# A graph network's node phases: padded to 128 rows with paired transposes, the first LayerNorm in five groups, and an earlier read at the end

### What is the reference?

```python
def _L0_gnn_ref(z, attn_l, attn_r, src, dst):
    el = z @ attn_l
    er = z @ attn_r
    e = jax.nn.leaky_relu(el[src] + er[dst], negative_slope=0.2)
    m = jax.ops.segment_max(e, dst, num_segments=n)
    ex = jnp.exp(e - m[dst])
    den = jax.ops.segment_sum(ex, dst, num_segments=n)
    rst = jax.ops.segment_sum(z[src] * (ex / den[dst])[:, None], dst, num_segments=n)
    return jax.nn.elu(rst)

def _L1_gnn_ref(x, edge_index, edge_attr, msg_w, msg_b, upd_w, upd_b):
    for l in range(3):
        m_in = jnp.concatenate([x[dst], x[src], edge_attr], axis=1)
        m = jax.nn.relu(m_in @ msg_w[l] + msg_b[l])
        agg = jax.ops.segment_sum(m, dst, num_segments=n)
        x = jax.nn.relu(jnp.concatenate([x, agg], axis=1) @ upd_w[l] + upd_b[l])
    return x

x = _layernorm(x + _L0_gnn_ref(x, L0_gnn_attn_l, L0_gnn_attn_r, src, dst), axis=-1)
x = _layernorm(x + _L1_gnn_ref(x, edge_index, edge_attr_16, ...), axis=-1)
```

### What does the change do?

The weights of a node phase are padded with zeros to 128 rows (message) and 128 columns (update), and the lower half of `x_t_raw` is cleared, so that these matmuls use all 128 rows or columns. A transpose takes two blocks at once (128 columns of 128 rows), two transposes for a unit instead of four, and ScalarE copies the result out in two copies of 64 partitions. The ratio, the ELU and the first LayerNorm are cut into five groups of 20 blocks, which VectorE and ScalarE interleave with the units of the first node phase; the minimum of the ELU and the squares go to ScalarE, and the preparation of the edge weights (`weights`) goes behind the groups. x1 is stored in five pieces, and at the end it is read when the last window has been copied from the buffer that it overwrites, not after the last accumulation. The squares of the second LayerNorm go to ScalarE as well. The lines removed around `layernorm` are those shown above and are left out here.

```diff
-        w_ij_sb = sb("w_ij_sb", [D, 2 * D])
+        z_raw = sb("z_raw", [PART, GU * GB * D])
...
-        w_u_sb = sb("w_u_sb", [PART, D])
+        w_u_sb = sb("w_u_sb", [PART, 2 * D])
...
-        bulk_a = shared[:, 0:NB * D].rearrange("p (b d) -> p b d", d=D)
-        bulk_b = p3_raw[:, 0:NB * D].rearrange("p (b d) -> p b d", d=D)
+        y_g = [shared[:, (3 + k) * n_st:(4 + k) * n_st].rearrange("p (b d) -> p b d", d=D) for k in range(3)]
+        z_g = [a.rearrange("p (b d) -> p b d", d=D) for a in (z_raw[:, :], rows_raw[:, 0:n_st])]
         rows = rows_raw[:, 0:2 * K * D].rearrange("p (b t d) -> p b t d", b=2, t=K)
-        x_t = x_t_raw[0:D, :].rearrange("p (u n) -> p u n", u=GU)
+        x_t2 = x_t_raw[:, :].rearrange("p (u n) -> p u n", u=GU)
+        x_t = x_t2[0:D]
...
-        xe = xs_t[:, 0:NB * (D + 2)].rearrange("p (b d) -> p b d", d=D + 2)
+        XE = NBP * PART - NB * (D + 2)
+        xe = xs_t[:, XE:NBP * PART].rearrange("p (b d) -> p b d", d=D + 2)
...
-            sp.wait_ge(s_x1, 1)
-            sp.dma_start(x1_dram, agg_raw[:, 0:NB * D]).then_inc(s_x1d, 16)
...
-                    sp.wait_ge(s_acc, LAYERS * TILES)
+                    sp.wait_ge(s_hot, LAYERS * (TILES + H))
                     sp.dma_start(p3_raw[:, 0:NB * D], x1_dram).then_inc(s_x1d, 16)
...
-                iterations(sp, GI, store_q)
+                if isinstance(n, int) and n == 0:
+                    for i in range(GI):
+                        lo, hi = i * n_st, min((i + 1) * n_st, NB * D)
+                        sp.wait_ge(s_x1, i + 1)
+                        sp.dma_start(x1_dram[:, lo:hi], agg_raw[:, lo:hi]).then_inc(s_x1d, 16)
+                        store_q(i, False)
+                else:
+                    iterations(sp, GI, store_q)
...
-                if isinstance(n, int) and n == 0:
-                    pool.wait_ge(s_x1d, 16)
+                fresh = isinstance(n, int) and n == 0
+                if fresh:
+                    for b in range(2):
+                        pool.wait_ge(s_eout[b], 16 * ITERS)
+                    nc.gpsimd.memset(x_t_raw[D:PART, :], 0.0).then_inc(s_under, 1)
+                    pool.wait_ge(s_under, 1)
 
                 def group(i, first):
                     g5 = held(pool, (n * GI + i) * GU)
+                    if fresh:
+                        pool.wait_ge(s_x1d, held(pool, i * 16 + 16))
+                        hold_waits(pool, s_past[0])
...
-            def root(n):
-                act.wait_ge(s_ln, n)
-                nc.scalar.activation(stat[:, 2, 0:NB], stat[:, 1, 0:NB], ACT.Sqrt, bias=eps[:, :],
-                                     scale=1.0 / D).then_inc(s_lna, 1)
-
-            act.wait_ge(s_ln, 5)
-            nc.scalar.activation(bulk_b, bulk_b, ACT.Exp).then_inc(s_lna, 1)
-            root(12)
+            def blocks_of(i):
+                return min(GU * GB, NB - i * GU * GB)
+
+            def exp_group(i):
+                e = z_g[i % 2][:, 0:blocks_of(i), :]
+                act.wait_ge(s_r, i + 1)
+                if i >= 2:
+                    act.wait_ge(s_x1, i - 1)
+                nc.scalar.activation(e, y_g[i % 3][:, 0:blocks_of(i), :], ACT.Relu, scale=-1.0).then_inc(s_neg, 1)
+                act.wait_ge(s_neg, i + 1)
+                nc.scalar.activation(e, e, ACT.Exp, scale=-1.0).then_inc(s_exp, 1)
+
+            def square_group(i):
+                act.wait_ge(s_y, i + 1)
+                nc.scalar.activation(z_g[i % 2][:, 0:blocks_of(i), :], y_g[i % 3][:, 0:blocks_of(i), :], ACT.Square
+                                     ).then_inc(s_sq, 1)
+
+            def root_group(i):
+                act.wait_ge(s_var, i + 1)
+                nc.scalar.activation(stat[:, 2, i * GU * GB:i * GU * GB + blocks_of(i)],
+                                     stat[:, 1, i * GU * GB:i * GU * GB + blocks_of(i)], ACT.Sqrt,
+                                     bias=eps[:, :], scale=1.0 / D).then_inc(s_dev, 1)
 
             def norm_root(i):
-                act.wait_ge(s_nm, held(act, i * N_NM) + 5)
+                nb = GU * GB
+                act.wait_ge(s_nm, held(act, i * N_NM) + 3)
+                y = p3_raw[:, ds(i * (nb * D), nb * D)]
+                nc.scalar.activation(shared[:, n_st:2 * n_st], y, ACT.Square).then_inc(s_nma, 1)
+                act.wait_ge(s_nm, held(act, i * N_NM) + 4)
...
                 def turned(i, first, g5, u):
                     act.wait_ge(s_tr, g5 + (u + 1))
-                    t = ps[0:D, u % 2, :]
                     if fresh:
                         if not first:
                             act.wait_ge(s_keep, g5 + (u + 1 - GU))
-                        nc.scalar.copy(x_t[:, u, :], t).then_inc(s_rl, 1)
+                        dest = x_t[:, u, :]
                     else:
                         hold_waits(act, s_past[3])
-                        nc.scalar.copy(xs_t[D:2 * D, ds((i * GU + u) * (GB * PART), GB * PART)], t
-                                       ).then_inc(s_ca, 1)
+                        dest = xs_t[D:2 * D, ds((i * GU + u) * (GB * PART), GB * PART)]
+                    dest = dest.rearrange("p (k j n) -> p k j n", j=2, n=PART)
+                    for j in range(2):
+                        last = nc.scalar.copy(dest[:, :, j, :], ps[j * D:(j + 1) * D, u % 2, 0:2 * PART].rearrange(
+                            "p (k n) -> p k n", n=PART))
+                    last.then_inc(s_rl if fresh else s_ca, 1)
...
-                iterations(act, GI, group)
+                if fresh:
+                    exp_group(0)
+                    for i in range(GI):
+                        square_group(i)
+                        if i > 0:
+                            root_group(i - 1)
+                        if i < GI - 1:
+                            exp_group(i + 1)
+                        if i > 0:
+                            group(i - 1, i == 1)
+                    root_group(GI - 1)
+                    group(GI - 1, False)
+                else:
+                    iterations(act, GI, group)
...
-                    for k in range(GB):
-                        last = nc.tensor.transpose(ps[0:D, u % 2, k * PART:(k + 1) * PART],
-                                                   stage[:, u, k, :], ident[:, :])
+                    for k in range(GB // 2):
+                        last = nc.tensor.transpose(ps[:, u % 2, k * PART:(k + 1) * PART],
+                                                   stage[:, u, 2 * k:2 * k + 2, :].rearrange("p b d -> p (b d)"),
+                                                   ident[:, :])
...
-                    nc.tensor.matmul(ps[0:D, 2 + u % 2, :], w_u_sb[:, :],
+                    nc.tensor.matmul(ps[:, 2 + u % 2, :], w_u_sb[:, :],
...
-                                                x_t[:, u, k * PART:(k + 1) * PART], w_ij_sb[:, :],
+                                                x_t2[:, u, k * PART:(k + 1) * PART], w_ij_sb[:, :],
...
+            def span(i):
+                return i * GU * GB, min((i + 1) * GU * GB, NB)
+
+            def ratio(i):
+                lo, hi = span(i)
+                y = y_g[i % 3][:, 0:hi - lo, :]
+                ln.link(v.tensor_tensor(agg0[:, lo:hi, :], agg0[:, lo:hi, :], agg1[:, lo:hi, :], ALU.add))
+                ln.link(v.tensor_scalar(stat[:, 0, lo:hi], agg0[:, lo:hi, 0], 1e-30, None, ALU.max))
+                ln.link(v.reciprocal(stat[:, 1, lo:hi], stat[:, 0, lo:hi]))
+                v.tensor_tensor(y, agg0[:, lo:hi, 1:D + 1],
+                                stat[:, 1, lo:hi].unsqueeze(2).to_broadcast([PART, hi - lo, D]), ALU.mult
+                                ).then_inc(s_r, 1)
+                dve.wait_ge(s_r, i + 1)
+
+            def centre(i):
+                lo, hi = span(i)
+                y, e = y_g[i % 3][:, 0:hi - lo, :], z_g[i % 2][:, 0:hi - lo, :]
+                dve.wait_ge(s_exp, i + 1)
+                ln.link(v.scalar_tensor_tensor(y, y, 0.0, xn[:, lo:hi, :], ALU.max, ALU.add))
+                ln.link(v.scalar_tensor_tensor(y, e, -1.0, y, ALU.add, ALU.add))
+                ln.link(v.tensor_reduce(stat[:, 0, lo:hi], y, AX.X, ALU.add))
+                ln.link(v.tensor_scalar(stat[:, 0, lo:hi], stat[:, 0, lo:hi], 1.0 / D, None, ALU.mult))
+                v.tensor_tensor(y, y, stat[:, 0, lo:hi].unsqueeze(2).to_broadcast([PART, hi - lo, D]), ALU.subtract
+                                ).then_inc(s_y, 1)
+
+            def scale(i):
+                lo, hi = span(i)
+                dve.wait_ge(s_sq, i + 1)
+                v.tensor_reduce(stat[:, 1, lo:hi], z_g[i % 2][:, 0:hi - lo, :], AX.X, ALU.add).then_inc(s_var, 1)
+                dve.wait_ge(s_dev, i + 1)
+                ln.link(v.reciprocal(stat[:, 3, lo:hi], stat[:, 2, lo:hi]))
+                v.tensor_tensor(agg[:, lo:hi, :], y_g[i % 3][:, 0:hi - lo, :],
+                                stat[:, 3, lo:hi].unsqueeze(2).to_broadcast([PART, hi - lo, D]), ALU.mult
+                                ).then_inc(s_x1, 1)
```

(68 more changed lines are left out.)

### Where does the old version spend its time?

One profiled execution on the slowest core, in us unless ns is written; L12 is line 12 of the kernel. 1 busy time (PEld: TensorE's weight loads), 2 busy tenths in 40 slices (PEclk: granted clock), 3 DMA queues, 4 the chain that ended last, 5 costly groups with the idle time before them and its releaser, 6 DMA issues.

```text
span 8828.6 us, 336332 instructions
## 1 busy us (share of the span) xinstructions
PE 5202.2 (59%) x103650; PEld 4735.1 (54%) x103650; DVE 6363.1 (72%) x24712; ACT 3156.4 (36%) x7461; POOL 6339.7 (72%) x6735
## 2 busy tenths in 40 slices
PE   3555555555566666666666666666666566666666
PEld 2444444444465565565655565655555555555554
DVE  7777778777777677777766777767766777677666
ACT  3444444444233333333333333333333333333333
POOL 5777777776377777777757777777766777777773
PEclk8666666666588888888888888888888888888887
DMA  4222222221111111111111111111111111111111
GB/s 70 43 43 44 44 44 43 44 43 39 43 38 38 38 38 38 39 38 38 37 38 38 39 38 38 38 38 39 38 34 41 39 38 38 38 38 38 38 39 47
DMA packets 442151, 355.86 MB, mean 40 GB/s; under 512 B 262171, under 2 KB 320521, under 8 KB 441003
## 3 DMA queue, kind: packets, MB, share of 16 engines
q0 software_dynamic: 210496, 217.67, 12.3%
q1 hardware_dynamic: 166491, 67.24, 3.1%
q10 hardware_dynamic: 64272, 63.32, 2.7%
HBM read 307.70 MB, written 40.00 MB: 39 GB/s over the span
## 4 chain that ended last, share of the span: by engine, by line
POOL 63%; issue 24%; DVE 4%; DMA 3%; PE 3%; ACTq 1%; POOLq 1%; DVEq 0%; ACT 0%; SPq 0%
POOL rows_raw L479 63%; DMA rows_raw<-x_ext,idx 2%; PE ps L869 1%; DVE shared L1060 1%; PE ps L855 1%; PE ps L842 1%; DVE ps L1054 1%; ACTq L1417 1%; DMA idx<-in_src_cols 1%; DMA rows_raw<-q_table,idx 1%; PE ps L772 0%; DVE shared L1038 0%; DVE p_raw L1049 0%; DVEq L1417 0%; POOLq L328 0%
## 5 line engine op out<-in xcount | busy, mean ns | idle before, releaser
L479 POOL DMA_INDIRECT rows_raw<-q_table,idx x4914 | 4666.8, 950 | 1529.3 <-issue 1495.0
L954 PE MATMUL ps<-w_e,edge_f 128*128 128x64 bf16 x14976 | 1462.0, 214 | 2243.5 <-ACT hot_t L716 2003.1
L1324 DVE TENSOR_TENSOR agg_raw<-agg_raw,ps 128x128 f32 x4992 | 1399.7, 280 | 1156.1 <-PE ps L917 597.3
L954 PEld LDWEIGHTS ps<-w_e,edge_f 128*128 128x128 bf16 x14976 | 929.6, 111 | 2347.3 <-ACT hot_t L716 2098.6
L479 POOL DMA_INDIRECT rows_raw<-x_ext,idx x1664 | 1587.7, 954 | 586.7 <-issue 532.2
L958 PE MATMUL ps<-shared,hot_t 128*128 128x64 bf16 x29952 | 1898.4, 213 | 0.0
L917 PE MATMUL ps<-shared 128*128 128x64 bf16 x29952 | 1570.7, 210 | 138.6 <-DVE agg_raw L1324 122.0
L716 ACT COPY hot_t<-ps 128x512 bf16<-128x512 bf16 x2496 | 1376.8, 591 | 607.0 <-PE ps L933 412.0
L958 PEld LDWEIGHTS ps<-shared,hot_t 128*128 128x128 bf16 x29952 | 1536.7, 112 | 0.0
L917 PEld LDWEIGHTS ps<-shared 128*128 128x128 bf16 x29952 | 1368.7, 111 | 207.3 <-DVE agg_raw L1324 200.7
L1313 DVE TENSOR_SCALAR shared<-iota,relc 128x256 bf16<-128x256 bf16 x5016 | 1437.2, 287 | 0.0
(11 more groups left out here) (168 smaller groups left out, 4998.6 us busy)
## 6 DMA issues: line engine op xcount, KB each, us to landing
rows_x<-q_table SPq DMA_DIRECT2D x9984, 0.2 KB
rows_raw<-q_table,idx POOLq DMA_INDIRECT x4914
edge_f<-e_parts ACTq DMA_DIRECT2D x309, 192.0 KB
rows_raw<-x_ext,idx POOLq DMA_INDIRECT x1664
e_parts<-x_t_raw SPq DMA_DIRECT2D x104, 192.0 KB, 2.1
x_t_raw<-in_edge_t SPq DMA_DIRECT2D x104, 128.0 KB
q_table<-shared SPq DMA_DIRECT2D x75, 128.0 KB, 2.0
idx<-in_src_cols ACTq DMA_DIRECT2D x309, 8.0 KB
```

Source lines behind the costliest of these rows:

```text
L479: nc.gpsimd.indirect_dma_start(dest[:, b, t, :], None, table, IndirectOffsetOnAxis(ap=idx[:, b, t:t + 1], axis=0)).then_inc(s, 16)
L954: nc.tensor.matmul(o, edge_f[:, b, h * H + t, :], w_e3[:, s, :], start=(s == 0), stop=False)
L1324: v.tensor_tensor(a, a, agg_slot(tau)[:, :, 0:D], ALU.add).then_inc(s_acc, 1)
```

### What were the times without the change?

| | before |
|---|---|
| median of three runs | 8831.06 us |
| profiled execution, its own time | 8830.41 us |
| its span | 8828.6 us |
| PE busy | 5202.2 us (59%) |
| DVE busy | 6363.1 us (72%) |
| ACT busy | 3156.4 us (36%) |
| POOL busy | 6339.7 us (72%) |
| chain that ended last | POOL 63%, issue 24%, DVE 4%, DMA 3%, PE 3% |

### Faster or slower?

The edit hardly moved the run time (-0.45%).

The changed kernel took 8783.51 us, the median of five runs (8780.55 to 8785.42), against 8820.6 us for the kernel before beside it: a ratio of 0.9955, 95% interval 0.9944 to 0.9967. Between the medians that is a gain of 37.1 us. The profiled execution took 8785.42 us, its span was 8783.6 us. Busy shares barely moved: VectorE 6351.2 us, GpSimd 6361.2, TensorE 5151.4.

What follows compares the result with a forecast made beforehand. Gathers on GpSimd were taken to set the attention and edge phases, unchanged; gains between them of 22 (front), 10 (node phases) and 13 us (end) made 45, so 8831 - 45 = 8786 us, 8768 to 8806 in 8 cases of 10.

Steps and rivals of the forecast that it cites:

- gathers set the edge phases and the change leaves them alone: Attention and edge phases: gathers on GpSimd set their time, and the change acts only on the stretches between them.
- interleaving the first LayerNorm with the first node phase brings about 22 us: Front: interleaved in groups, VectorE becomes the limit; gain about 22 us, the largest and least certain term.
- the 122.8 us from which the forecast was counted: Front: VectorE's work before the change; less squares and minimum, 6.7 and 3.4 us, about 113 us remain.
- the 15 to 25 us assumed: Front: added cost of in-order waits for ScalarE's exponential and root in each group and the last group's unoverlapped units.
- the cost of the two stages one after the other: Front before the change: first stage 77 us, nearly all VectorE work, second 81 us with VectorE busy 50; 158 us together.
- half the transposes saves 0.25 us a unit, 5 us in each of two node phases: Second and third node phase: TensorE paces 25 units; about 6 us a phase, 5 after ScalarE's second copy, 10 together.
- the early read of x1 takes the 10 us wait from the end: End: x1 is read once the last window is prepared, hidden behind the last sums, removing VectorE's 9.97 us wait.
- the squares on ScalarE count as nothing at the end, and the transposes bring 3 us there: End: squares stay in the same serial chain, counted as nothing; fewer transposes in the last node phase give about 3 us.
- ScalarE might hold VectorE back in the front until it is longer than before: Front: ScalarE's one order makes groups run serially; front grows some 30 us, time about 8840 us; slower given 0.02.

### Why the time came out as predicted, and where the reasons did not hold

The predicted 8786 us lies 2.5 us from the measured 8783.51, but three of its steps were wrong, and their errors offset each other: that the total came out is in good part luck. The forecast gain was 45 us, counted from 8831 us; between the medians beside each other, 8820.6 and 8783.51 us, it was 37.1.

In what follows the front is the stretch of the attention's ratio, the first LayerNorm and the first node phase, the end is the last node phase with the second LayerNorm, and a unit is four blocks of nodes. The main cause of the gain is the padding of the two products of a node phase, the message product to all 128 rows and the update to all 128 columns: put alone into the kernel before, it took 8798.16 us against 8829.93 beside it, when the whole change took 8791.18. The prediction gave it no term. In the front it works through TensorE's clock: in the units of the first node phase the granted clock was 0.50 with 64-row products and 0.90 with the padding put in alone, eight products fell from 2.07 to 1.06 us, and the front from 150.6 to 134.0 us. In the second and third node phase the clock was nearly the same without it and with it (0.89 and 0.90 in the second), and the unit shrank, from 2.64 to 2.19 us. The other parts overlap with it: with only the padding undone in the changed kernel, the median was 8813.78 us, a ratio of 0.9995 to the kernel before beside it, but of the 48.1 us by which the front, the node phases and the end had shortened, only 14.5 were lost in the execution that was profiled (8804.65 us). Why other executions took up to 8854 us stays open.

- **That gathers set the edge phases and the change leaves them alone: right.** They took 2068.8 to 2070.6 us each before and 2070.6 to 2071.9 after. The few us more are not explained.
- **That interleaving the first LayerNorm with the first node phase brings about 22 us: size right, reason half wrong.** The front went from 150.6 to 126.5 us. VectorE's work was forecast at 113 us and measured at 113.6, but the 122.8 us from which the forecast was counted held 4.7 us of the attention phase's last accumulations, which lie ahead of the front: without them it would have been 108. Its waits were somewhat fewer than the 15 to 25 us assumed (12.8 us, 126.5 less 113.6). But with the interleaving undone in the changed kernel the front was 138.2 us, so that it accounts for 11.7 of the 24.1 us. And the padding alone, with the LayerNorm over all blocks at once, brought the front to 134.0 us. The failed step is the cost of the two stages one after the other, which was taken as fixed at 158 us: with the interleaving undone the second stage still shrank by itself, from 81.6 to 61.9 us, while the first, now in groups, grew from 69.0 to 76.3. The two parts overlap in what they save: each hides time of the slow unit loop, and so with interleaving in place the padding is worth only 3.5 us in the front.
- **That half the transposes saves 0.25 us a unit, 5 us in each of two node phases: wrong.** They gained 9.5 and 8.0 us, and with four transposes put back in the changed kernel they took the same time (73.5 and 70.8 us against 73.4 and 70.6). It is the padding that shortened them: alone in the kernel before it brought 11.0 and 8.5 us. Without the padding the pairs are worth 3.7 and 4.3 us, near the forecast's 5. In the kernel before, TensorE loaded the weights of the 64-row message product only when the update was over, 0.81 us of waiting in each unit; with both products on all 128 rows and columns the load starts after 0.24 us, while the update runs, and the unit fell from 2.64 to 2.19 us. That the held load is all of it is not shown: from the start of the update to that of the product the unit lost 0.14 us, and in its two other steps 0.12 and 0.19. Nor does a run separate the 128 rows of one product from the 128 columns of the other. At 2.19 us a unit VectorE's stage copies and splits are as slow as TensorE (21 units took 2.18 us each with pairs), and a shorter transpose finds nothing to shorten. The Trainium skill's page "TensorE: Matmul & The Clock Gate", section "Part 2: What happens when you issue a matmul", says that TensorE pulls weight loads ahead of running matmuls when the row groups don't conflict or the load goes to the background weight buffer. The trace agrees as far as a load goes ahead in the padded kernel; which of the two conditions held no run here tells.
- **That the early read of x1 takes the 10 us wait from the end: right.** VectorE waited 9.97 us for it before and not at all after.
- **That the squares on ScalarE count as nothing at the end, and the transposes bring 3 us there: wrong.** The end gained 6.5 us and not 13. With the squares put back on VectorE it was 4.3 us shorter. ScalarE still had a unit's copies and activation to do first (in one group the values were ready at 8711.63 us and the square began at 8712.88), so VectorE waited 12.9 us in five waits for squares that took 1.5 us each on VectorE itself. The transposes brought no more than 0.7 us: with four of them the end took 90.0 us against 89.3, less than the 3 us by which this end differed between two traces of the changed kernel.
- **That ScalarE might hold VectorE back in the front until it is longer than before: it did not happen.** VectorE waited 6.7 us for the roots. In the front ScalarE loads its tables seven times, 1.28 us each, where it did so once, as Exp and Sqrt alternate by group. The Trainium skill's page "ScalarE: Activation LUTs", section "What ACT_TABLE_LOAD costs", gives about 1283 ns for a load; the trace agrees with 1.28 us.

So of the terms, front and node phases came out 2 and 7.5 us better and the end 6.5 us worse, and the edge phases with the attention phase gave back 3 us: 48.1 less 3.1 is 45.0 us between the two profiled executions. That this is the forecast's 45 is luck twice over: the errors cancel, and the profiled execution of the kernel before, 8830.41 us, was one of its longer ones.

### What carries over to other kernels?

Before counting instructions saved on TensorE, look at what it does between them: a weight load that waits for the preceding matmul to end, and a clock at half speed, are both visible in the trace, and padding both products to all 128 rows and columns ended both here for the price of a few zeros. Two cures of the same hole do not add up, so the worth of a part has to be measured both alone and as the last one left out. Moving a step of a serial chain to another engine does not pay where that engine is still busy when the step comes up, as ScalarE was for the squares here.

### What did the runs show of the hardware?

```profile
4431.87:4439.90 8.03, 5.25 (x15) 2.36 (x16) 3.76 (x15) 2.14 (x4) 2.62 (x6) 0.50 0.00 1
4440.62 1.16 PE L869 MATMUL ps<-w_ij_sb,x_t_raw 64*128 64x128 f32 x8
```

It then stayed at 1.00 for 64.8 us, with such a product in each unit but an update in each too. Whether 64-row products and transposes alone would have kept it there, no run tells.

- **VectorE's small operations vary in length.** In the second node phase after, casts of 128x256 that take 0.29 us took 0.46, 0.70 and twice about 1.15 us, at times at which GpSimd copied; no run here separates the two, so that GpSimd is the cause is not shown.
